# Key weights loaded in two other parts on two queues, 17 idle products, and new orders of steps

**Profiler page.** How to read it: one execution, slowest core, us unless ns; L and a number is a source line. 1 busy time by engine, 2 the same in 40 slices (tenths; PEclk the granted TensorE clock), 3 DMA queues, 4 the chain that set the end, 5 groups by cost and what they waited for, 6 DMA issues and landing times.

```text
span 192.7 us, 5289 instructions
## 1 busy us (share of the span) xinstructions
PE 182.3 (95%) x2160; PEld 121.6 (63%) x2160; DVE 137.9 (72%) x344; ACT 106.6 (55%) x225; POOL 59.7 (31%) x72
## 2 busy tenths in 40 slices
PE   7889998989899999999999999989999999999993
PEld 5335994655443645456567898978875647755773
DVE  0787899133657699766999899857289993989612
ACT  1159986787879277553979675487513332122210
POOL 3475699534044009005083553640004000000000
PEclk9999999999999999999999999999999999999999
DMA  5994000000030000330000000000293001930001
GB/s 174 338 413 190 3 0 5 0 3 5 0 122 0 0 0 3 99 145 5 3 5 3 3 3 3 3 3 0 68 268 108 3 0 51 319 123 0 3 0 54
DMA packets 6441, 12.21 MB, mean 63 GB/s; under 512 B 673, under 2 KB 2434, under 8 KB 6418
## 3 DMA queue, kind: packets, MB, share of 16 engines
q1 hardware_dynamic: 5696, 10.83, 16.7%
q10 hardware_dynamic: 722, 1.06, 1.7%
HBM read 11.33 MB, written 0.56 MB: 62 GB/s over the span
## 4 chain that ended last, share of the span: by engine, by line
PE 77%; DVE 7%; POOL 5%; DMA 3%; issue 3%; ACT 2%; SPq 1%; DVEq 0%
PE bank L915 67%; PE bank L911 9%; DMA wc<-in_wc_dram 3%; DVE yz L804 1%; POOL xb L468 1%; POOL yz L479 1%; POOL rs L452 1%; DVE xn L667 1%; DVE nm L754 1%; ACT layer L546 1%; ACT xn L565 1%; DVE x L814 1%; ACT kT L520 1%; PE bank L1062 1%; POOL rs L449 1%
## 5 line engine op out<-in xcount | busy, mean ns | idle before, releaser
L915 PE MATMUL bank<-v,wc 128*128 128x512 f32 x64 | 30.7, 600 | 0.0
L654 ACT ACTIVATE yz<-bank 128x512 f32<-128x512 f32 x18 | 10.7, 597 | 32.1 <-PE bank L915 31.4
L490 POOL TENSOR_TENSOR layer<-layer,rr 128x512 f32<-128x512 f32 x16 | 16.4, 1042 | 22.1 <-DVE rr L841 22.1
L915 PEld LDWEIGHTS bank<-w,yz 128*128 128x128 f32 x144 | 18.7, 192 | 7.3 <-issue 6.7
L895 DVE TENSOR_TENSOR yz<-yz,bank 128x512 f32<-128x512 f32 x18 | 12.2, 685 | 11.6 <-PE bank L915 11.6
L915 PE MATMUL bank<-w,yz 128*128 128x128 f32 x144 | 19.0, 275 | 0.0
L915 PE MATMUL bank<-w_o,layer 128*128 128x128 f32 x128 | 15.7, 277 | 0.3 <-issue 0.3
L915 PEld LDWEIGHTS bank<-w_o,layer 128*128 128x128 f32 x128 | 15.0, 192 | 1.6 <-issue 1.4
L911 PE MATMUL bank<-ident,layer 128*128 128x128 f32 x104 | 15.0, 277 | 0.9 <-DVE layer L749 0.7
L915 PEld LDWEIGHTS bank<-v,wc 128*128 128x128 f32 x64 | 10.7, 190 | 7.9 <-issue 6.7
L911 PEld LDWEIGHTS bank<-ident,layer 128*128 128x128 f32 x104 | 11.7, 143 | 5.4 <-DVE layer L749 1.6
(11 more groups left out here) (151 smaller groups left out, 363.6 us busy)
## 6 DMA issues: line engine op xcount, KB each, us to landing
kT<-cw_rows_dram SPq DMA_DIRECT2D x16, 256.0 KB, 5.0
wc<-in_w_dram SPq DMA_DIRECT2D x2, 576.0 KB, 4.2
w<-in_w_dram SPq DMA_DIRECT2D x1, 576.0 KB, 3.4
ctxA<-in_ctxT_dram SPq DMA_DIRECT2D x2, 256.0 KB, 5.5
x<-in_x_dram ACTq DMA_DIRECT2D x2, 256.0 KB, 5.7
ctxB<-in_ctxT_dram SPq DMA_DIRECT2D x2, 256.0 KB, 7.0
w<-in_w_dram SPq DMA_DIRECT2D x1, 512.0 KB, 7.9
wc<-in_wc_dram SPq DMA_DIRECT2D x1, 512.0 KB, 8.7
```

Of the source, the lines that this page charges most:

```text
L490: done(pool.tensor_tensor(e, e, rr1[:, u, :].unsqueeze(2).broadcast_to([P, C1, HD]), ALU.mult), *step)
L654: done(act.activation(sl[:, i % 3, :], ps("G", g, e)[:, :], ACT.Silu), *step)
L915: return pe.matmul(out, lhsT, rhs, start=start, stop=stop, skip_group_check=True)
```

**Starting point.**

- time, median of 2 runs: 194.94 us (194.05 to 195.84)
- the profiled execution: time, span: 194.4 us, 192.7 us
- TensorE products (PE), busy: 182.3 us, 95% of the span
- TensorE weight loads (PEld), busy: 121.6 us, 63%
- VectorE (DVE), busy: 137.9 us, 72%
- ScalarE (ACT), busy: 106.6 us, 55%
- GpSimd (POOL), busy: 59.7 us, 31%
- granted TensorE clock: 1.00 in every slice
- chain that ended last: PE 77%, DVE 7%, POOL 5%, DMA 3%, issue 3%, ACT 2%

**Task.**

```python
# layer 0: x += g_xattn[0] * xattn0(x, ctx, mask);  x += g_ffn[0] * ffn0(layernorm(x))
qn, kn = rmsnorm(q) * SCALE, rmsnorm(k)               # 2 heads of 64; keys from context and latents
attn = softmax(where(mask, qn @ kn.T, -max)); out = (attn @ v) @ Wo.T
h = bit_linear(x, w1)                                 # activations to 8 bits, weights to -1, 0, 1
h = silu(depthwise_conv1d(h)); y = bit_linear(h, w2)  # hidden width 512
# layer 1: x += g_xattn[1] * xattn1(layernorm(x), ctx);  x += g_ffn[1] * moe(layernorm(x))
q, k, v = x @ Wq, context @ Wk, context @ Wv          # 16 heads of 64; Wk, Wv: 96 x 1024
out = (softmax(q @ k.T * scale) @ v) @ Wo + bo
scores = sigmoid(x @ gate_w.T); top 2 of 8 experts    # silu(x w1.T) * (x w3.T) @ w2.T, and a shared expert
```

**Patch.** The key weights lie in DRAM, and in the buffer `wc`, in another order: the 64-channel blocks of the first four column blocks (256 columns), those of the last four (256 columns), then the 32-channel blocks of all eight (256 columns). The first 256 columns (128 KB) come as one transfer, the first of ScalarE's queue, and serve `kTA.g.0` and `kTA.g.1`. The other 512 columns (256 KB) come as one transfer, the second of SyncE's queue, and serve `kTA.g.2`, `kTA.g.3` and both `kT1` steps. One idle product is dropped. The lists of steps of all engines and the table of banks are new; their openings are shown.

```diff
 PE = """
-    kTA.0.1 kTA.0.0 kTA.0.3 kTA.0.2 kT1.0.0 kT1.0.1 kTA.1.0 cnT.0 kTA.1.1 lnT.0 kT1.1.0 lnT.1 qk0.0 qk0.1 qk0.3 cnT.1
-    qk0.2 v0.0 qk0.7 qk0.6 v0.2 qk0.4 qkT0.1 qk0.5 qkT0.0 v0.1 wsum qkT0.2 qkT0.3 v0.3 S0.0 kTA.1.3 qkT0.6 qkT0.4
-    qkT0.7 qkT0.5 kTA.1.2 P0T.1 P0T.0 S0.1 pv0.0 kT1.1.1 vA.1 y0.0 P0T.3 vA.0 P0T.2 v1.0 pv0.1 vA.3 vA.2 v1.1 y0.1
-    xqT.0 vA.4 h0.0.0 h0.0.1 h0.0.3 h0.0.2 vA.5 zT.0.3 zT.0.1 xqT.1 zT.0.0 zT.0.2 h0.1.2 s2b.0 h0.1.1 h0.1.0 h0.1.3
...
+    kTA.0.1 kTA.0.3 kTA.0.0 kT1.0.0 kTA.0.2 kT1.0.1 kTA.1.0 kTA.1.1 lnT.0 cnT.0 kT1.1.0 qk0.0 qk0.1 v0.0 qk0.3 cnT.1
+    qk0.2 lnT.1 v0.1 qk0.6 qk0.7 qkT0.1 qk0.5 qkT0.0 qk0.4 qkT0.2 qkT0.3 v0.2 S0.0 qkT0.6 kTA.1.2 kTA.1.3 kT1.1.1
+    qkT0.4 qkT0.5 P0T.1 qkT0.7 wsum v0.3 P0T.0 vA.1 pv0.0 S0.1 y0.0 vA.0 v1.0 vA.2 P0T.2 vA.3 v1.1 P0T.3 vA.5 pv0.1
+    xqT.0 y0.1 h0.0.0 h0.0.1 h0.0.2 h0.0.3 vA.4 zT.0.0 zT.0.1 zT.0.2 xqT.1 zT.0.3 h0.1.1 h0.1.0 s2b.0 h0.1.2 v1.2
...
 ACT = """
-    kT1_out.0.2 gates kT1_out.0.3 kT1_out.0.4 kT1_out.0.5 kT1_out.0.7 kT1_out.0.6 kT1_out.0.1 kT1_out.0.0 cnT_out.0
-    lnT_out.0 kT1_out.1.2 kT1_out.1.3 kT1_out.1.0 sq.0 sq.1 lnT_out.1 cnT_out.1 sq.2 sq.3 v0_out.0 sq.7 kT1_out.1.1
-    sq.6 v0_out.2 sq.4 qkT0_out.1 sq.5 qkT0_out.0 v0_out.1 qkT0_out.2 qkT0_out.3 v0_out.3 exp0.1 exp0.0 qkT0_out.4
...
+    kT1_out.0.1 kT1_out.0.0 kT1_out.0.2 kT1_out.0.3 gates kT1_out.0.4 kT1_out.0.6 kT1_out.0.7 lnT_out.0 kT1_out.0.5
+    cnT_out.0 kT1_out.1.3 kT1_out.1.2 sq.0 sq.1 kT1_out.1.0 kT1_out.1.1 sq.3 cnT_out.1 sq.2 lnT_out.1 v0_out.1 sq.6
+    sq.7 qkT0_out.1 sq.5 qkT0_out.0 qkT0_out.2 qkT0_out.3 sq.4 v0_out.2 v0_out.0 qkT0_out.6 exp0.1 exp0.0 kT1_out.1.7
...
 DVE = """
-    stats.0.0 stats.0.1 cnorm.0 gq xnorm.0.0 xnorm.0.1 cnorm.1 mask ssr.0 ssr.1 wabs ssr.2 ssr.3 ssr.7 nqk.1 ssr.6
-    nqk.0 ssr.4 nqk.2 ssr.5 nqk.3 wquant max0.1 nqk.6 max0.0 nqk.4 rcp0.1 nqk.7 nqk.5 rcp0.0 max0.3 max0.2 rcp0.3
-    rcp0.2 x1.0 stats.1.0 quant.0 x1.1 stats.1.1 conv.0.0 conv.0.1 quant.1 amc.0.3 amc.0.1 amc.0.0 amc.0.2 am2.0 zq.0
...
+    stats.0.0 stats.0.1 xnorm.0.0 cnorm.0 gq wabs mask cnorm.1 ssr.0 ssr.1 xnorm.0.1 ssr.3 ssr.2 nqk.0 nqk.1 ssr.6
+    ssr.7 nqk.2 nqk.3 ssr.5 nqk.6 ssr.4 nqk.7 max0.1 max0.0 nqk.5 rcp0.1 nqk.4 rcp0.0 wquant max0.2 max0.3 x1.0 rcp0.2
+    stats.1.0 rcp0.3 quant.0 x1.1 stats.1.1 conv.0.0 conv.0.1 quant.1 amc.0.0 amc.0.2 amc.0.1 amc.0.3 am2.0 zq.0
...
-WARM = 18
+WARM = 17
...
         wc = wc_all[0:DC, 0:2304]
 
 
-        w_k1 = wc_all[:, 0:768].rearrange("p (q n) -> p q n", q=2)
+        w_ka = wc_all[:, 0:512].rearrange("p (q n) -> p q n", q=2)
+        w_kb = wc_all[:, 512:768].rearrange("p (q n) -> p q n", q=2)
         w_va, w_vb = wc_all[:, 768:1280], wc_all[:, 1280:1792]
         cols96 = wc_all[0:DC, 2304:2306]
         w_ck, w_cv = wc[:, 2048:2176], wc[:, 2176:2304]
...
         @block.sync
         def _(sp):
             sp.dma_start(ctxA[:, 0:HN], ctxT_d[0:P, 0:HN]).then_inc(s["in_ctxA0"], 16)
-            sp.dma_start(wc_all[:, 0:384], wc_d[:, 0:384]).then_inc(s["in_wk1a"], 16)
+            sp.dma_start(wc_all[:, 256:768], wc_d[:, 256:768]).then_inc(s["in_wk1b"], 16)
             sp.dma_start(ctxB[:, 0:HN], ctxT_d[P:2 * P, 0:HN]).then_inc(s["in_ctxB0"], 16)
-            sp.dma_start(wc_all[:, 384:768], wc_d[:, 384:768]).then_inc(s["in_wk1b"], 16)
             sp.dma_start(wc_all[0:DC, 2048:2306], wc_d[0:DC, 2048:2306]).then_inc(s["in_wckv"], 16)
             sp.dma_start(w0_all[:, 0:540], w0_d[:, 0:540]).then_inc(s["in_w0a"], 16)
             sp.dma_start(ctxA[:, HN:2 * HN], ctxT_d[0:P, HN:2 * HN]).then_inc(s["in_ctxA1"], 16)
...
         @block.scalar
         def _(act):
             ctx_v, x_v = (d.rearrange("p (t d) -> p t d", t=T) for d in (ctx_d, x_d))
+            act.dma_start(wc_all[:, 0:256], wc_d[:, 0:256]).then_inc(s["in_wk1a"], 16)
             for g in range(2):
                 act.dma_start(ctx[:, half(g), :], ctx_v[:, half(g), :]).then_inc(s[f"in_ctx{g}"], 16)
                 act.dma_start(x[:, half(g), :], x_v[:, half(g), :]).then_inc(s[f"in_x{g}"], 16)
...
                     wait(pe, s[f"in_ctxA{g}"], 16)
                     for n in range(2):
                         r = rows64(n)
-                        i = mm(ps(*step, n=n)[:, :], w_k1[r, q, a[1] % 2 * P:(a[1] % 2 + 1) * P],
+                        i = mm(ps(*step, n=n)[:, :], w_ka[r, q, a[1] % 2 * P:(a[1] % 2 + 1) * P],
                                ctxA[r, half_tokens(g)], stop=False)
                 elif name == "kT1":
 
                     g, q = a
+                    wait(pe, s["in_wk1b"], 16)
                     wait(pe, s[f"in_ctxB{g}"], 16)
                     for n in range(4):
                         r = rows32(n)
-                        i = mm(ps(*step, n=n)[:, :], w_k1[r, q, 2 * P:3 * P], ctxB[r, half_tokens(g)], start=False)
+                        i = mm(ps(*step, n=n)[:, :], w_kb[r, q, :], ctxB[r, half_tokens(g)], start=False)
                 elif name == "vA":
 
                     t = a[0]
...
     wk, wv = v["L1_xattn_Wk"], v["L1_xattn_Wv"]
     chunk = lambda c, rows: wk[rows, c * P:(c + 1) * P]
     low, high = slice(0, 64), slice(64, 96)
-    keys = lambda q: cat(*[stack(chunk(4 * q + 2 * p, low), chunk(4 * q + 2 * p + 1, low)) for p in range(2)],
-                         stack(*[chunk(4 * q + n, high) for n in range(4)]))
+    ka = lambda q: cat(*[stack(chunk(4 * q + 2 * p, low), chunk(4 * q + 2 * p + 1, low)) for p in range(2)])
+    kb = lambda q: stack(*[chunk(4 * q + n, high) for n in range(4)])
     ckv = np.zeros((P, 258), np.float32)
     ckv[0:DC] = cat(tr(v["L0_xattn_Wkv"]), col(v["L0_xattn_ln_x_g"]), col(v["L0_xattn_ln_x_b"]))
     arrays = {
...
         "mask": v["mask_BxS2_bk0"].reshape(1, B * S),
         "w0": cat(cols, tr(v["L1_ffn_gate_w"]), tr(v["L0_xattn_Wq"]), tr(v["L0_xattn_Wlkv"]), tr(v["L0_xattn_Wo"]),
                   tr(v["L0_ffn_w1"]), w2_0),
-        "wc": cat(*[keys(q) for q in range(2)], stack(wv[0:64, 0:512], wv[0:64, 512:1024]),
+        "wc": cat(ka(0), ka(1), kb(0), kb(1), stack(wv[0:64, 0:512], wv[0:64, 512:1024]),
                   stack(*[wv[64:96, 0:512], wv[64:96, 512:1024]] * 2), np.zeros((P, 256), np.float32), ckv),
         "wq1": np.ascontiguousarray(v["L1_xattn_Wq"]),
         "wo1": np.ascontiguousarray(wo1),
```

More of the change, by code:

```diff
@@ L1 @@
 PE = """
-    kTA.0.1 kTA.0.0 kTA.0.3 kTA.0.2 kT1.0.0 kT1.0.1 kTA.1.0 cnT.0 kTA.1.1 lnT.0 kT1.1.0 lnT.1 qk0.0 qk0.1 qk0.3 cnT.1
-    qk0.2 v0.0 qk0.7 qk0.6 v0.2 qk0.4 qkT0.1 qk0.5 qkT0.0 v0.1 wsum qkT0.2 qkT0.3 v0.3 S0.0 kTA.1.3 qkT0.6 qkT0.4
-    qkT0.7 qkT0.5 kTA.1.2 P0T.1 P0T.0 S0.1 pv0.0 kT1.1.1 vA.1 y0.0 P0T.3 vA.0 P0T.2 v1.0 pv0.1 vA.3 vA.2 v1.1 y0.1
-    xqT.0 vA.4 h0.0.0 h0.0.1 h0.0.3 h0.0.2 vA.5 zT.0.3 zT.0.1 xqT.1 zT.0.0 zT.0.2 h0.1.2 s2b.0 h0.1.1 h0.1.0 h0.1.3
-    f0.0 v1.2 zT.1.3 zT.1.1 zT.1.2 vA.7 vA.6 zT.1.0 v1.3 xT1.0 s2b.1 qT1.0.4 qT1.0.7 qT1.0.1 qT1.0.2 qT1.0.0 f0.1
@@ L7 @@
[L7 to L11, removed]
@@ L12 @@
-    f1.0.8 U.1.2 f1b.0 G.1.3 U.1.3 U.1.1 G.1.5 U.1.5 f1.1.1 G.1.4 U.1.4 G.1.8 f1.1.2 G.1.6 f1.1.3 U.1.6 f1.1.4 G.1.7
-    f1.1.5 U.1.7 f1.1.6 U.1.8 f1.1.7 f1.1.8 f1b.1
+    kTA.0.1 kTA.0.3 kTA.0.0 kT1.0.0 kTA.0.2 kT1.0.1 kTA.1.0 kTA.1.1 lnT.0 cnT.0 kT1.1.0 qk0.0 qk0.1 v0.0 qk0.3 cnT.1
+    qk0.2 lnT.1 v0.1 qk0.6 qk0.7 qkT0.1 qk0.5 qkT0.0 qk0.4 qkT0.2 qkT0.3 v0.2 S0.0 qkT0.6 kTA.1.2 kTA.1.3 kT1.1.1
+    qkT0.4 qkT0.5 P0T.1 qkT0.7 wsum v0.3 P0T.0 vA.1 pv0.0 S0.1 y0.0 vA.0 v1.0 vA.2 P0T.2 vA.3 v1.1 P0T.3 vA.5 pv0.1
@@ new lines @@
+    xqT.0 y0.1 h0.0.0 h0.0.1 h0.0.2 h0.0.3 vA.4 zT.0.0 zT.0.1 zT.0.2 xqT.1 zT.0.3 h0.1.1 h0.1.0 s2b.0 h0.1.2 v1.2
+    zT.1.2 f0.0 h0.1.3 zT.1.0 zT.1.1 zT.1.3 vA.6 xT1.0 vA.7 qT1.0.0 s2b.1 qT1.0.1 qT1.0.5 qT1.0.6 qT1.0.4 qT1.0.7 f0.1
+    qT1.0.3 qT1.0.2 v1.3 S1.0 S1.2 xT1.1 S1.1 qT1.1.2 qT1.1.4 qT1.1.5 qT1.1.1 qT1.1.7 qT1.1.3 P1T.1 P1T.0 S1.3 pv1.0
+    P1T.2 qT1.1.6 qT1.1.0 y1.0 P1T.3 S1.4 pv1.1 P1T.6 P1T.4 P1T.5 S1.5 pv1.2 P1T.7 y1.1 P1T.9 y1.2 pv1.3 S1.7 P1T.10
+    y1.3 P1T.8 P1T.11 S1.6 pv1.5 pv1.4 xT3.0 y1.5 P1T.15 gate.0 G.0.0 U.0.0 P1T.14 P1T.12 y1.4 P1T.13 cwT.0 pv1.7
@@ L14 @@
+    f1.0.0 pv1.6 y1.7 y1.6 G.0.1 U.0.1 G.0.2 U.0.2 G.0.3 f1.0.1 U.0.3 f1.0.2 G.0.4 U.0.4 xT3.1 f1.0.3 G.0.6 gate.1
+    U.0.6 G.1.0 G.0.5 U.0.7 f1.0.4 cwT.1 U.0.5 G.0.7 U.1.0 f1.0.5 G.0.8 U.0.8 f1.1.0 f1.0.6 G.1.1 f1.0.7 U.1.1 G.1.2
+    U.1.2 f1.0.8 G.1.4 f1.1.1 f1b.0 U.1.4 G.1.5 G.1.3 U.1.5 G.1.7 U.1.3 f1.1.2 G.1.8 f1.1.3 G.1.6 f1.1.4 U.1.6 f1.1.5
+    U.1.7 f1.1.6 U.1.8 f1.1.7 f1.1.8 f1b.1
 """
 ACT = """
-    kT1_out.0.2 gates kT1_out.0.3 kT1_out.0.4 kT1_out.0.5 kT1_out.0.7 kT1_out.0.6 kT1_out.0.1 kT1_out.0.0 cnT_out.0
@@ L17 @@
-    lnT_out.0 kT1_out.1.2 kT1_out.1.3 kT1_out.1.0 sq.0 sq.1 lnT_out.1 cnT_out.1 sq.2 sq.3 v0_out.0 sq.7 kT1_out.1.1
-    sq.6 v0_out.2 sq.4 qkT0_out.1 sq.5 qkT0_out.0 v0_out.1 qkT0_out.2 qkT0_out.3 v0_out.3 exp0.1 exp0.0 qkT0_out.4
-    qkT0_out.7 qkT0_out.5 qkT0_out.6 P0T_out.1 P0T_out.0 exp0.3 oT0_out.0.1 oT0_out.0.0 exp0.2 kT1_out.1.6 kT1_out.1.4
```

(46 more changed lines are left out.)

**Forecast.** TensorE was taken to set the pace almost everywhere, busy 182.3 of 192.7 us. Gains of 0.43 + 0.48 + 0.4 = 1.3 us at the start plus 0.2 us from later orders gave 194.94 - 1.5 = 193.4 us, range 191.4 to 195.5.

**After the run.** The kernel needs nearly the same time, 0.34% more.

| | before | after |
|---|---|---|
| time, median | 194.25 us (193.38 to 195.84, 40 runs) | 195.13 us (193.84 to 198.92, 41 runs) |
| ratio to before | | 1.0034, 95% interval 1.0018 to 1.005 |
| profiled execution: time, span | 194.4 us, 192.7 us | 194.33 us, 192.6 us |
| PE, PEld, DVE, ACT, POOL busy | 182.3, 121.6, 137.9, 106.6, 59.7 us | 182.8, 121.6, 139.4, 108.9, 59.1 us |
| chain that ended last | PE 77%, DVE 7%, POOL 5%, DMA 3% | PE 54%, DVE 15%, POOL 11%, DMA 9% |

The change makes the kernel 0.3% slower; 193.4 us had been forecast. All ratios here are taken over the executions within 1.5% of a kernel's fastest (of the changed kernel's 41, five are not), the medians over all, so the two can differ. The execution that the profiler caught is 0.8 us quicker than the median of the changed kernel, so its trace shows only a part of the loss.

What follows compares the result with a forecast made beforehand.

Steps and rivals of the forecast that it cites:

- The three gaps of TensorE's opening: TensorE's start: waits of 0.43 us for key weights and 0.48 for ScalarE vanish; 0.4 counted for earlier start, including 0.45 gap.
- The 128 KB ahead of ctx and x: Opening loads: ctx and x land behind 128 KB more; priced at nothing, because their products come later.
- The lead carries on: After 13 us: the 1.3 us shift should carry through, TensorE having 0.09 us idle to 28 us, 2.46 from 28 to 60.
- The later orders: From 28 to 60 us: new orders move weight quantization behind the first softmax maxima, given 0.2 us; later ones only rearrange products.
- the way to the other side: Attention and feed-forward: TensorE waits for later quantized weights or a bank; 2.46 us idle doubles, 196.1 us; slower by over 2% 0.03.

**Why the forecast was wrong: two orders gave back more than the key weights won.**

The forecast was 193.4 us, a gain of 0.8%; the kernel became 0.34% slower (ratio 1.0034, 1.0018 to 1.005). The measured 195.13 us lie inside the stated range of 191.4 to 195.5, but on the other side of the kernel before. The main cause, shown by undoing it alone, is one place in the new GpSimd order, to which the forecast gave no term: the two bias products, which wait for the gates and through them for a transfer, stand ahead of the second half's LayerNorm scale. With these steps swapped back the changed kernel took 194.14 us, ratio 0.9958 (0.9927 to 0.999): 0.76%, some 1.5 us, and enough to turn the loss into a gain. The second cause is the new orders from layer 1's attention on: with those of before put back, the ratio was 0.9987 (0.9964 to 1.001), 0.47% or some 0.9 us better. The intervals leave each of the two uncertain by 0.3 to 0.4 points, so which is the larger isn't certain. With both undone the ratio was 0.9911 (0.9879 to 0.9944), by it 1.7 us faster than before. That this is close to the 1.5 us of the forecast doesn't confirm the forecast's terms.

Step by step:

- **The three gaps of TensorE's opening go: right.** The forecast counted 1.3 us up to 13 us. In the trace the second half's key products start at 11.48 instead of 13.04 us, 1.56 us sooner, with no wait for key weights or for ScalarE.
- **The 128 KB ahead of ctx and x cost nothing, as their products come later: wrong.** With x later, GpSimd began the first half's LayerNorm scale at 9.07 us instead of 7.48, later by as much as TensorE had become sooner. And the forecast left out what stands behind x in the same queue, the rows with the biases and gates: they landed at 9.8 to 10.3 us in four traces with the old loads, and at 11.5 to 12.6 us in seven with the new ones. With the new loads and all the old orders, where ScalarE makes the gates early, ScalarE stood 2.20 us for the rows and TensorE 2.79 us for ScalarE; that run gained nothing (ratio 1.0025, 0.9992 to 1.0057). The Trainium skill, in "DMA: Bandwidth & Descriptors", section "Issuing engines are not separate DMA queues", has it that transfers started by different engines run on the same DMA engines and interleave. The trace agrees: over the first 12 us the DMA engines moved 287 GB/s before and after, so the key weights on the other queue came sooner only as others came later.
- **The lead carries on because TensorE has only 0.09 us idle from 13 to 28 us: wrong.** A busy engine said nothing of who sets its pace once it comes earlier. In the kernel before, the second half's LayerNorm scale (`rstd.0.1`) ran ahead of the bias products at 10.76 us, so the rows were on no path. In the changed kernel the chain runs rows, gates, two bias products, `rstd.0.1`, context normalization, sums for q and k, roots of them. `rstd.0.1` starts at 13.76 us, and at 11.62 us with the swap. Most of the difference is the order itself: the two products take 1.5 us, the wait for the gates 0.79 us, of which ScalarE stood 0.27 us for the rows (0.3 to 0.8 us in the four traces with this order). GpSimd so starts the roots at 20.12 us, only 0.58 us before the kernel before did (20.70), and TensorE idles 1.46 us in that stretch: 0.68 us for a normalization behind that scale, 0.67 us for no reason that the trace shows.
- **The later orders only rearrange the same products and win 0.2 us: wrong.** From layer 1's attention on they cost about 0.9 us. The forecast named TensorE's waits in the later stages as the way to the other side, but looked for them in the quantized weights between 28 and 60 us, where TensorE's idle time fell from 2.46 to 1.05 us; in the traces they come in the expert stage, behind the trip of the router weights through DRAM. Where that trip's write took 3.03 us instead of 1.46, in the kernel before with the new late orders, TensorE waited 1.50 us instead of 0.16. That this trip is the reason why the new late orders are the slower ones isn't settled: with the write left out the changed kernel got 0.68% faster, but the kernel before got 0.57% faster too, and its own trace had shown no wait of TensorE there.

The trace after the change has the same span as the one before (192.6 and 192.7 us), while the medians lie 0.9 us apart. Both places that lost time wait in part for a transfer, and its length varied from execution to execution: the rows took 8.0 to 9.3 us to land in seven traces with the new loads, the write of the router weights 1.44 to 3.03 us. A single trace shows one draw of that.

**What to carry to other kernels.**

When a transfer moves up in a queue, look at what stands behind it in that queue and at the first step of each engine that waits for it; an engine with a fixed list makes everything behind that step wait too. Put steps that wait for a transfer, and that nobody needs soon, behind those on which others wait, also where the list order looks harmless: one swap was worth 0.76% here. A gain ahead of a busy engine carries only if every engine that feeds it comes earlier as well, and a single trace can understate a loss that hangs on the length of a transfer.

**What the runs showed of the hardware.**

- In and behind a transfer-heavy stretch TensorE stood without any wait of the program. With the write of the router weights left out of the kernel before, so that the broadcasts ran early, it stood 3.42 us for "issue" in a run of small 64x64 products, from a stretch of three microseconds with the DMA engines 92% busy into one with 28%. With the same left out of the changed kernel a gap of 2.71 us ended at 113.04 us, after the broadcasts (no DMA from 111 to 114 us). In the nine other traces the longest gap for "issue" is 1.2 us. The profile lists one transfer of instructions in the stretch where the first gap began, so late code is a possible reason, but no run separates it. The Trainium skill, in "Runtime: NRT & Kernel Launch", section "Instruction fetch mechanics", says that the sequencer fetches code through a DMA queue of its own and that crossing from one block of code to the next is mostly hidden; if these gaps are code, it was not hidden here.
- In the three microseconds in which the gap of 3.42 us ended the mean granted clock was 0.60, and in the next three, with TensorE busy throughout, 0.50, that is 1.2 instead of 2.4 GHz; the gap had come right before. Around the end of the gap of 2.71 us it was 0.73 and 0.70 in two such windows.
- VectorE's sum of router scores and bias (128x32) took 0.19 us in the kernel before and 1.05 us in the changed one, where a GpSimd product ran from 130.10 to 131.14 us beside it. It is so in all five traces with the new late orders and in none of the six with the old ones. The Trainium skill, in "SBUF — State Buffer", section "Who interferes with whom", says that a VectorE instruction with two inputs in SBUF contends with a GpSimd instruction that reads SBUF, and that the later one blocks; the trace agrees, with VectorE ending at 131.19 us. The chain of waits doesn't run through this sum in the changed kernel's trace, so it isn't shown to have cost time.
